# Half-precision splits and the down scaling reordered, and TensorE given constant multiplications in two early waits

## What was changed

ScalarE runs one Silu on a constant ahead of its first normalisation. TensorE multiplies a tile of ones into an unused bank 100 times before it waits for the weights' maximum, and 36 times between the spreading of the maximum and the first projection. Each `kd` is spilled in its own turn of the `ahead` loop, behind the transposes, and no longer at the start of the next. In `early` the splits of `kd` and `v` of unit n stand at the end of the same slot and no longer in the next one. The masked scores of slot 1 and the second `masked` of each early slot are taken earlier on VectorE, and in `slot` the product stands ahead of the moments of the second half of the output, the scaling of that half at the end of its own slot.

```diff
+        warm = ones.bitcast(F16)
@@ sync: ahead
                 if k:
                     spill_v(k - 1)
-                    spill_kd(k - 1)
...
                 if k + 2 < units:
                     turn_x(k + 2)
+                spill_kd(k)
...
                 if n <= units:
                     spill_v(n - 1)
-                    spill_kd(n - 1)
+                    if s:
+                        spill_kd(n - 1)
@@ scalar
+            act.wait_ge(eps_d, 3)
+            nc.scalar.activation(small[:, 63:64], eps_t[:, 0, 0:1], ACT.Silu)
             x_normalise(0)
...
             def early(s):
                 n, u = s + LEAD, s - 1
-                v_hi(n - 1)
+                if s == 0:
+                    v_hi(n - 1)
                 probs_hi(s, 0, 0)
-                if s:
-                    kd_hi(n - 1)
                 state_hi(s, 0)
...
                 state_hi(s, 1)
+                kd_hi(n)
+                v_hi(n)
                 o_hi(s)
...
             def slot(s):
-                if n == units:
-                    v_hi(n - 1)
-                    kd_hi(n - 1)
                 if attends:
                     probs_hi(s, 0, 0)
                 silu(v, 0)
                 if attends:
                     state_hi(s, 0)
+                h_hi(v, 0)
+                if attends:
+                    probs_hi(s, 0, 1)
+                silu(v, 1)
                 if v >= 1:
                     y2_normalise(v - 1, 1)
-                h_hi(v, 0)
-                if attends:
-                    probs_hi(s, 0, 1)
-                silu(v, 1)
@@ tensor
+            pe.wait_ge(eps_d, 3)
+            for n in range(100):
+                nc.tensor.matmul(b_up[:, 0:2 * P], warm[:, 0:P], warm, start=True, stop=True)
             spread_w_max()
+            for n in range(36):
+                nc.tensor.matmul(b_up[:, 0:2 * P], warm[:, 0:P], warm, start=True, stop=True)
@@ gpsimd: early and slot, kd_lo and v_lo moved as on scalar; in slot
+                h_lo(v, 0)
                 if v >= 1:
                     inverse_std_of(LN_Y2, v - 1, 1)
-                h_lo(v, 0)
+                if attends:
+                    probs_lo(s, 0, 1)
                 if v >= 1:
                     final(v - 1, 1)
-                if attends:
-                    probs_lo(s, 0, 1)
@@ vector: early
-                masked(s, 0, 0)
+                if s == 0:
+                    masked(s, 0, 0)
...
+                masked(s, 1, 0)
                 out_sum(s, 0)
-                masked(s, 1, 0)
...
                 state_lo(s, 1)
+                if s == 0:
+                    masked(s + 1, 0, 0)
                 o_max(s, 0)
@@ vector: slot
-                if v >= 1:
-                    y2_scale(v - 1, 1)
                 if attends:
                     masked(s, 0, 0)
                     carry_and_state(s, 0)
+                product(v, 0)
                 if v >= 1:
                     y2_moments(v - 1, 1)
-                product(v, 0)
...
                 y2_scale(v, 0)
+                if v < units - 1:
+                    y2_scale(v, 1)
                 y2_moments(v, 0)
```

More of the change, by code:

```diff
@@ L638, in slot @@
                     state_hi(s, 0)
-                if v >= 1:
-                    y2_normalise(v - 1, 1)
                 h_hi(v, 0)
@@ L644, in slot @@
                 silu(v, 1)
+                if v >= 1:
+                    y2_normalise(v - 1, 1)
                 h_hi(v, 1)
@@ L1043, in early @@
                 state_decay(s, 0)
-                v_lo(n - 1)
+                if s == 0:
+                    v_lo(n - 1)
                 probs_lo(s, 0, 0)
-                if s:
-                    kd_lo(n - 1)
                 q_lo(n, 0)
@@ L1064, in early @@
                 probs_lo(s, 1, 1)
+                kd_lo(n)
+                v_lo(n)
             def slot(s):
```

## The computation

```python
x = x + layernorm(attention(layernorm(x)))      # x is 4 x 1024 x 512, float32
x = x + layernorm(ffn(layernorm(x)))

def attention(x):                                # 16 heads of 32
    q, k, v = split(x @ w_qkv.T + b_qkv)
    # by chunks of 128 tokens, with a state S of 32 x 32 for each head
    inter = (q * decay_q) @ S
    intra = ((q @ k.T) * dmask) @ v
    S = lam_c * S + (k * decay_k).T @ v
    return (inter + intra) @ w_out.T + b_out

def ffn(x):                                      # weights rounded to float8 e4m3, 512 -> 1536 -> 512
    gate = silu((x @ gate_q) * gate_scale)
    return ((gate * ((x @ up_q) * up_scale)) @ down_q) * down_scale
```

## The kernel as it stood

| what | before |
|---|---|
| median of 3 runs | 999.03 us (996.81 to 999.39) |
| profiled execution, its own time | 997.04 us |
| its span | 995.2 us |
| mean granted clock of TensorE | 0.992 |
| PE busy | 942.1 us (95%) |
| DVE, POOL, ACT busy | 690.7, 686.8, 506.0 us |
| window 20 to 200 us, PE busy | 178.2 of 180 us |
| window 200 to 280 us, PE busy, clock | 72.17 of 80 us, 0.96 |
| window 280 to 330 us, PE busy, clock | 39.69 of 50 us, 0.97 |
| window 330 to 950 us, PE busy | 614.6 of 620 us |

### One profiled run, no edit

How to read it: one execution, slowest core, us unless ns; L and a number is a source line. 1 busy time by engine, 2 the same in 40 slices (tenths; PEclk the granted TensorE clock), 3 DMA queues, 4 the chain that set the end, 5 groups by cost and what they waited for, 6 DMA issues and landing times.

```text
span 995.2 us, 21723 instructions
## 1 busy us (share of the span) xinstructions
PE 942.1 (95%) x8362; PEld 698.2 (70%) x8362; DVE 690.7 (69%) x1355; ACT 506.0 (51%) x985; POOL 686.8 (69%) x837
## 2 busy tenths in 40 slices
PE   1999999999786999999999999999999999999996
PEld 1777777786565867777776777767677776777764
DVE  7998999885588766667666666767667676766322
ACT  3656565554555645446463545645445464544522
POOL 2799898886666857658595675848568584765733
PEclk9999999999899999999999999999999999999998
DMA  9699899989759956838386582947748395522110
GB/s 345 192 276 257 234 276 301 267 229 274 209 126 217 200 113 137 171 80 191 86 167 125 134 179 56 198 97 153 152 103 191 64 181 113 133 64 44 34 32 22
DMA packets 297640, 159.86 MB, mean 161 GB/s; under 512 B 141632, under 2 KB 272832, under 8 KB 297408
## 3 DMA queue, kind: packets, MB, share of 16 engines
q1 hardware_dynamic: 296672, 157.86, 66.5%
q10 hardware_dynamic: 864, 0.61, 0.2%
HBM read 82.93 MB, written 41.94 MB: 125 GB/s over the span
## 4 chain that ended last, share of the span: by engine, by line
PE 62%; DVE 12%; POOL 9%; issue 5%; DMA 5%; SPq 5%; ACT 3%; POOLq 0%; DVEq 0%; ACTq 0%
PE bank L825 25%; PE bank L843 15%; PE att L802 8%; PE bank L718 3%; DMA dram_kd<-kd_hl 3%; PE att L718 2%; DVE stats L1244 2%; PE bank L733 2%; POOL rstd L930 2%; POOL vv L973 2%; PE att L788 2%; DVE state L1304 2%; POOL kd_hl L964 1%; POOL rstd L934 1%; PE bank L746 1%
## 5 line engine op out<-in xcount | busy, mean ns | idle before, releaser
L825 PE MATMUL bank<-f_pool,up_q 128*128 128x256 f16 x1536 | 183.5, 273 | 5.9 <-DVE w_pool L1375 5.9
L825 PE MATMUL bank<-f_pool,gate_q 128*128 128x256 f16 x1536 | 183.4, 273 | 3.2 <-ACT w_pool L560 3.0
L843 PE MATMUL bank<-down_q,w_pool 128*128 128x512 f16 x768 | 168.3, 379 | 0.0
L825 PEld LDWEIGHTS bank<-f_pool,up_q 128*128 128x128 f16 x1536 | 149.2, 98 | 26.6 <-DVE w_pool L1375 9.5
L1375 DVE SCALAR_TENSOR_TENSOR w_pool<-bank,us_t,w_pool 128x256 f32<-128x256 f32 x192 | 84.1, 479 | 116.3 <-PE bank L825 82.6
L825 PEld LDWEIGHTS bank<-f_pool,gate_q 128*128 128x128 f16 x1536 | 146.8, 98 | 24.3 <-ACT w_pool L560 4.5
L989 POOL TENSOR_TENSOR att_pool<-p,att_pool 128x512 f16<-128x512 f32 x128 | 145.9, 1162 | 11.8 <-ACT att_pool L514 11.8
L927 POOL TENSOR_TENSOR rstd<-mv,eps_t 128x1 f32<-128x1 f32 (+1 forms) x112 | 30.7, 274 | 170.2 <-DVE mv L1247 169.2
L1003 POOL TENSOR_TENSOR w_pool<-w_pool 128x512 f16<-128x512 f32 x96 | 111.4, 1163 | 38.7 <-ACT w_pool L566 38.7
L843 PEld LDWEIGHTS bank<-down_q,w_pool 128*128 128x128 f16 x768 | 74.1, 98 | 86.9
L458 ACT ACTIVATE w_pool<-w_pool,rstd 128x512 f32<-128x512 f32 x32 | 26.0, 813 | 149.5 <-POOL rstd L934 149.5
(11 more groups left out here) (139 smaller groups left out, 1776.6 us busy)
## 6 DMA issues: line engine op xcount, KB each, us to landing
xr<-in_x SPq DMA_DIRECT2D x32, 512.0 KB, 4.5
dram_qk<-qk_hl SPq DMA_DIRECT2D x64, 256.0 KB, 5.0
att_pool<-dram_qk SPq DMA_DIRECT2D x64, 256.0 KB, 5.3
f_pool<-dram_qk SPq DMA_DIRECT2D x64, 256.0 KB, 5.3
dram_v<-vv SPq DMA_DIRECT2D x32, 256.0 KB, 3.0
dram_kd<-kd_hl SPq DMA_DIRECT2D x32, 256.0 KB, 3.7
qn_pool<-dram_qk SPq DMA_DIRECT2D x32, 256.0 KB, 6.4
out_x<-w_pool SPq DMA_DIRECT2D x32, 256.0 KB, 2.2
```

What stands on the lines that cost most here:

```text
L825: ins = nc.tensor.matmul(b[:, j * TOK:(j + 1) * TOK], w[:, k, o * P:(o + 1) * P], x1_hl[:, v % 2, part, k], start=(k == 0 and part == 0), ...
L843: ins = nc.tensor.matmul((b_gate, b_up)[t][:, :], h_hl[:, part, k, t * P:(t + 1) * P], down_q[:, k], start=(k == 0 and part == 0), stop=(k ...
```

## Measured

About level: a run takes 0.37% less time than it did.

| | before | after |
|---|---|---|
| median, 20 runs each | 996.88 us (994.99 to 1001.0) | 993.31 us (992.14 to 997.88) |
| ratio | | 0.9963, 95% interval 0.9953 to 0.9972 |
| span of the profiled execution | 995.2 us | 991.2 us |
| mean granted clock | 0.992 | 0.995 |
| end of the first `down` (first mixed slot) | 359.7 us | 351.1 us |

The change made the kernel 3.6 us faster, and not 16. The last two lines of the table say where to look: by the first mixed slot's end the changed kernel was 8.6 us ahead, and by the last it was 4.0 us ahead. The mixed slots, which were to bring 3 us, lost 4.6.

A forecast was written before the change was run, and what follows sets the result against it. The prediction took TensorE, busy 95% of the span, as the bound, with the change acting on its waits and slow clock. Terms 2.5 + 6.5 + 1.5 + 2.8 + 3 = 16 us gave 983 us, range 975 to 991 us 8 times in 10.

The forecast's parts named there:

- the last term: Mixed slots: 13 TensorE waits for the product sum to 5.9 us; half counted, as earlier scaling delays GpSimd and ScalarE: 3 us.
- Start: First 48 projections: warmed ahead, they run at the second group's rate, less waits for the weights' halves: about 2.5 us, kept.
- First early slot: Earlier spill ends TensorE's 5.23 us wait and slow multiplications: 5.2 + 2.5 us, less about 1.2 for scores' low half: 6.5 us.
- Second early slot: The 2.09 us wait for masked scores goes, but masking stands 1.3 us ahead of the output's maximum: net 1.5 us.
- First mixed slot: The splits and Silu's table load leave ScalarE's path, worth one wait of 2.8 us.
- The strongest way to the other side: Mixed slots' order opens a new 1.5 us wait in each of 14, 21 us against 16: 1004 us; slower given chance 0.02.

## Afterwards

### Why the prediction was wrong

The forecast was 983 us, with 975 to 991; the kernel took 993.3, 3.6 us less than before. **The step that failed is the last term, that the reordered mixed slots would win 3 us.** They lost 4.6 us, and the main cause is one line: scaling the second half of the output at the end of its own slot. With that line alone put back, the changed kernel took 982.4 us, 11 us less than with it. With it kept and the rest of the slot's order put back, it took 999.8 us, more than before the change.

The measured gain of 3.6 us has this account. The spill of kd in its own turn of the loop, made alone, takes the kernel before to 989.9 us, a gain of 7.8 us. The constant multiplications bring 2.0 us, by the run without them. The new order of product, normalisation and split brings 6.4 us (988.8 to 982.4 us without the early scaling, 999.8 to 993.3 us with it). The early scaling takes 11 us away again. These add up to 5.2 us. The rest of the change, the masked scores and splits moved in the early slots and the Silu ahead, was not timed alone; by the trace the two stages in which it acts lost 0.7 us, and the last 0.9 us is no more than the kernel before itself differed between the turns (medians of 996.5 to 997.8 us).

The five terms add up to 16.3 us, and the same stages of the trace to 4.0 us. Of the 12.3 us between them 7.6 lie in the mixed slots, 3.2 in the first mixed slot, 1.9 in the second early slot and 0.8 at the start, and the first early slot gave 1.1 more than its term. Term by term, by the leads of TensorE in the traces:

- Start, forecast 2.5 us, came to 1.66 in the trace. The mechanism was right: in the same 2 us there were 11 multiplications before and 21 after. The group of 48 took 2.3 us less, with the 0.3 us of waiting for the weights' halves in it that the term had allowed for. The other 0.66 us is that the maximum of the weights was ready at 17.04 us instead of 16.38, since the first transfer of x landed that much later in this execution. In four other profiled kernels with the same start the lead was 1.52, 1.71, 2.03 and 2.15 us. In the two lowest the 36 constant multiplications took 5.45 and 5.53 us instead of 4.09, and the first projection began 5.9 us behind the start of the maximum's spreading instead of 5.1. The Trainium skill, "TensorE: Matmul & The Clock Gate", section "Part 1: The HAM clock gate (the "warmup" mystery)", has the array at 1.2 GHz when it has been idle and at 2.4 GHz after sustained work. By that page the multiplications that follow an idle stretch run at half the rate, and the counts of 11 and 21 agree.
- First early slot, forecast 6.5 us, came to 7.6. The wait of ScalarE for the previous spill was rightly read as the cause of the 5.23 us gap of TensorE, and the slow multiplications behind it as its second half: the granted clock of 245 to 260 us was 0.87 and is 1.00. The 1.2 us that I took off for the scores' low half did not come.
- Second early slot, forecast 1.5 us, came to -0.4. The 2.09 us wait for the masked scores did go, but TensorE waited 2.4 us for the low half of the state and 3.4 us for the transposed attention output, where it had waited 0.9 us and not at all. The masking stands 1.3 us ahead of the output's maximum, as forecast, and in addition VectorE's four low halves of the state took 2.92 us instead of 1.17 us, since GpSimd's splits had been moved beside them. With these splits moved away again the four took 1.16 us. I had counted those splits as free, as GpSimd was idle there.
- First mixed slot, forecast 2.8 us, came to -0.35. The wait for the silu shrank from 2.8 to 1.0 us, as the splits and the load of Silu's table (1.28 us) no longer stood ahead of it. A new wait of 1.5 us for the low half of the state at its start (4.35 us for the four instructions of the slot before, beside GpSimd, against 2.15 us before the change) took most of that back. The granted clock was also lower at the slot's start: 0.72 in 299 to 311 us, against 0.86 in 308 to 320 us, the same part of the slot before the change.
- The other mixed slots, forecast 3 us, came to -4.56. The prediction did name the 0.7 us by which the early scaling pushes GpSimd and ScalarE back, and charged half of the gain for it; the push took all of the gain and more. It reaches the product first: without the early scaling the product ends 6.8 us behind the end of `down`, before TensorE asks for it at 7.3 us, and with it at 7.6 us, so 0.3 us of the old wait of 0.5 us stay (a slot of the middle of the run). It goes on through the slot: 23 us behind the end of `down` TensorE loses 0.4 us at a pair of masked scores (13 waits over the span, and 4 with the scaling put back). So in three slots of four the change won 0.2 us at the product and lost 0.4 us at the masked scores. One of these three lost 0.3 us more at a silu, and 0.2 us of it stay with the scaling put back, so they belong to the new order. The fourth slot won 0.8 us at the product and lost 0.6 us at a silu and 0.4 us at the masked scores. Without the scaling the slots take 0.2 to 0.6 us less than before the change, so the order itself was worth twice what I gave it.

The strongest way to the other side, new waits in the mixed slots, was the right one to name. It was put at 1.5 us in each and at a few chances in a hundred. It came, but by the early scaling and not by the order: 0.7 us in each slot against the same kernel without that scaling.

### What to carry to other kernels

When an instruction that waits for the last result of a group is put ahead of one that waited for an earlier result, what stands behind the earlier one can be late by the difference, and here it was, by 0.7 us on VectorE, GpSimd and ScalarE. Follow that delay to the end of the loop's body and not only to the next wait, since a loop in which TensorE is 99% busy (613.9 of 620 us before the change) has little slack. Look also at the waits of TensorE's operand loads: with the early scaling put back they were 10.7 us less between 360 and 950 us, and those of its multiplications only 4.0 us less. A buffer's release (here the spill of the unit before) belongs close behind what fills it: here its place in the queue of transfers was worth 7.8 us. And two edits that look like one idea should be timed apart, as here one was worth 6.4 us and the other cost 11.

### What the runs showed of the hardware

- A VectorE instruction with both inputs in SBUF and 128 elements for each of 32 partitions took 0.28 us by the median and up to 1.18 us in the kernel after, the duration of one GpSimd instruction of 512 elements (1.16 us). Four in a row took 1.17 us with GpSimd idle (before the change), 2.92 us beside two of its instructions, and 4.35 us in the next slot. Moved away from GpSimd, the four of 2.92 us took 1.16 us. The Trainium skill, "SBUF — State Buffer", section "Who interferes with whom", says that a VectorE instruction with two SBUF inputs contends with a GpSimd instruction that reads SBUF, and calls the port pair that they share an exclusive lock; the trace agrees, with 0.28 us against 1.18 us for one instruction.
- At the start the granted clock reads 1.00 in both kernels while TensorE issued 11 and 21 matmuls of one shape in 2 us.
- After a wait of 3.4 us the output projection ran 24 multiplications in 5.35 us in one kernel and in 7.04 us in another (granted clock in 275 to 282 us: 1.00 and 0.86). The two differ by 1.2 us in when the wait began. A wait of this length may cost the lower of the two clock levels or not. So may a shorter one: behind a wait of 2.4 us at the same place of the same early slot, 62 multiplications began in 270 to 275 us at a granted clock of 1.00 in the changed kernel, and 42 at 0.66 in the kernel with the early scaling put back.
